# A gated recurrence: the mixing row in SBUF instead of PSUM

## What was changed

The mixing row is allocated as an SBUF tile of its own; before it was the first 48 columns of a PSUM bank. It has the same shape, type, element order, writers (two activations of ScalarE) and readers (two scans of VectorE).

```diff
         bank_memory = pb("bank_memory")
         memory = bank_memory[:, 0:MEMORY * G]
-        mix_row = pb("bank_mix")[:, 0:MIX * G]
+        mix_row = sb("mix", [P, MIX * G], fp32)[:, :]
```

## The program it belongs to

```python
def step(h, x_t):
    fused = sigmoid(concatenate([x_t, h], axis=-1) @ w_W + w_b)
    hidden_state, output_state = split(fused, 2, axis=-1)     # reset gate, update gate
    memory_state = x_t @ wx_W + wx_b + hidden_state * (h @ wh_W + wh_b)
    h_new = output_state * h + (1.0 - output_state) * tanh(memory_state)
    return h_new, h_new
# out = x + all h_new; x is 8 x 512 x 256, h is 8 x 256, w_W is 512 x 512, wx_W and wh_W are 256 x 256
```

## The kernel as it stood

| | |
|---|---|
| time, median of 3 runs | 894.09 us (892.11 to 894.84) |
| profiled execution: its own time | 894.82 us |
| profiled execution: span of the trace | 892.7 us |
| TensorE matmul busy | 799.5 us, 90% |
| VectorE busy | 528.1 us, 59% |
| ScalarE busy | 383.9 us, 43% |
| GpSimd busy | 235.2 us, 26% |
| mean granted TensorE clock | 0.513 of full speed |

### One profiled run, no edit

One profiled execution on the slowest core, in us unless ns is written; L12 is line 12 of the kernel. 1 busy time (PEld: TensorE's weight loads), 2 busy tenths in 40 slices (PEclk: granted clock), 3 DMA queues, 4 the chain that ended last, 5 costly groups with the idle time before them and its releaser, 6 DMA issues.

```text
span 892.7 us, 51482 instructions
## 1 busy us (share of the span) xinstructions
PE 799.5 (90%) x20806; PEld 718.6 (80%) x20806; DVE 528.1 (59%) x2720; ACT 383.9 (43%) x2185; POOL 235.2 (26%) x1047
## 2 busy tenths in 40 slices
PE   3999999999999999999999999999999999999997
PEld 2888888888888888888888888888888888888887
DVE  5565655655656556556555555566555555565565
ACT  3444444444444444444444444444444444444443
POOL 3222222222222222222222222222222222222222
PEclk9555555555555555555555555555555555555555
DMA  2000000000000000000000000000000000000000
GB/s 92 3 12 12 12 12 0 12 12 12 12 12 0 12 12 12 12 0 12 12 12 12 12 0 12 12 12 12 6 6 12 12 12 12 0 12 12 12 6 6
DMA packets 10231, 10.26 MB, mean 11 GB/s; under 512 B 1264, under 2 KB 9712, under 8 KB 10224
## 3 DMA queue, kind: packets, MB, share of 16 engines
q1 hardware_dynamic: 9936, 10.10, 3.6%
q10 hardware_dynamic: 288, 0.07, 0.0%
HBM read 5.97 MB, written 4.19 MB: 11 GB/s over the span
## 4 chain that ended last, share of the span: by engine, by line
PE 62%; DVE 16%; ACT 15%; issue 5%; DMA 1%; SPq 0%; POOL 0%; ACTq 0%; POOLq 0%; DVEq 0%
PE bank_r L487 29%; PE bank_z L487 18%; DVE highs L389 15%; PE bank_c L499 14%; ACT bank_mix L294 10%; ACT bank_mix L298 5%; DMA wi<-w_input 1%; DVE wi L374 0%; DVE tops L330 0%; PE bank_c L446 0%; PE bank_z L446 0%; PE bank_r L446 0%; SPq L186 0%; ACT wi L273 0%; SPq L177 0%
## 5 line engine op out<-in xcount | busy, mean ns | idle before, releaser
L487 PEld LDWEIGHTS bank_r<-highs,ws 128*128 128x128 f16 x4096 | 148.3, 105 | 155.4 <-DVE highs L389 155.4
L384 DVE TENSOR_TENSOR_SCAN bank_memory<-reset_row,bank_c 128x48 f32<-128x48 f32 x512 | 134.4, 263 | 217.3 <-ACT reset_row L290 217.3
L487 PE MATMUL bank_r<-highs,ws 128*128 128x8 f16 x4096 | 191.7, 170 | 75.0 <-DVE highs L389 36.3
L245 POOL TENSOR_TENSOR unscaled<-carry,shrink 128x16 f32<-128x16 f32 x512 | 114.1, 223 | 547.5 <-DVE carry L391 547.5
L316 ACT ACTIVATE carry<-carry 128x16 f32<-128x16 f32 x512 | 116.5, 228 | 206.4 <-DVE carry L391 200.8
L389 DVE TENSOR_TENSOR_SCAN highs<-bank_mix,carry 128x48 f16<-128x48 f32 x512 | 131.8, 257 | 120.0 <-ACT bank_mix L298 120.0
L487 PE MATMUL bank_z<-highs,ws 128*128 128x8 f16 x4096 | 181.6, 168 | 0.0
L290 ACT ACTIVATE reset_row<-bank_r 128x16 f32<-128x16 f32 x512 | 98.3, 192 | 160.2 <-PE bank_r L487 160.2
L487 PEld LDWEIGHTS bank_z<-highs,ws 128*128 128x128 f16 x4096 | 148.8, 104 | 0.0
L499 PE MATMUL bank_c<-pairs,ws 128*128 128x16 f16 x2048 | 143.8, 191 | 0.0
L294 ACT ACTIVATE bank_mix<-bank_z 128x16 f32<-128x16 f32 x512 | 86.0, 168 | 126.9 <-PE bank_z L487 126.9
(11 more groups left out here) (73 smaller groups left out, 817.3 us busy)
## 6 DMA issues: line engine op xcount, KB each, us to landing
X<-x SPq DMA_DIRECT2D x33, 128.0 KB, 2.1
y<-X SPq DMA_DIRECT2D x32, 128.0 KB, 1.7
ws<-w_state SPq DMA_DIRECT2D x2, 384.0 KB, 3.7
wi<-w_input SPq DMA_DIRECT2D x2, 384.0 KB, 6.0
bias<-bias ACTq DMA_DIRECT2D x1, 64.0 KB, 4.2
h_sb<-h ACTq DMA_DIRECT2D x1, 8.0 KB, 3.6
```

Of the source, the lines that this page charges most:

```text
L245: nc.gpsimd.tensor_tensor(unscaled[:, new, :], state(new), state_shrink.broadcast_to([P, G]), ALU.mult).then_inc(unscaled_ready, 1)
L384: nc.vector.tensor_tensor_scan(memory, reset_row[:, :], memory_sums(par, sg), 0.0, ALU.mult, ALU.add).then_inc(memory_ready, 1)
L487: last = nc.tensor.matmul(step_sums(gate, par, sg, o), weights(ws, part, kc, gate, o), half_columns(half, q, kc), start=False, stop=True, ...
```

## Measured

New time over old: 1.0165, so slower.

With the mixing row in SBUF the kernel takes 908.5 us (908.18 to 909.32, 4 runs), against 894.3 us before. The ratio is 1.0165, with a 95% interval of 1.0147 to 1.0183: the change makes the kernel slower by some 1.6%. The profiled execution took 908.18 us with a span of 906.1 us, 13.4 us more than the span of before.

The account below looks back on a forecast made before the run. The prediction took one serial chain per time step, about 1.70 us, 512 times, as the bound. 894.1 + 12.3 us for the tanh's SBUF write made 906.4 us; a few ns back from the scan gave 905 us, range 880 to 910.

Parts of the forecast that it names:

- main term: The tanh ahead of the first scan: writing SBUF takes it from 168 to 192 ns, 24 ns a step, 12.3 us.
- the 49 ns: First scan: 257 ns against about 208 for 48 elements; put down to its slower pace per element, which the change leaves alone.
- the strongest rival: The 49 ns are the PSUM operand's price: scan about 208 ns, 25 ns a step gained, 881 us; any faster result 0.27.
- The sigmoid grows too, but the tanh overlaps its tail.: ScalarE's two activations filling the mixing row: the sigmoid's longer SBUF write adds nothing, only the tanh's 24 ns a step counts.
- A few ns given back by the scan: First scan, now reading the row from SBUF: a small gain that takes the sum from 906.4 to 905 us.
- under the matmuls: The other scan and the copies on VectorE: they finish under the matmuls and stay as they are; no size given.
- nothing ends later than the first scan: End of each step's chain: the tanh's tail and then the first scan, 0.27 us, are on the path in full.

## Looking back

### Why the prediction was right

The prediction forecast 905 us, slower, in 880 to 910 us; 908.5 us were measured. Its direction and its main term were right. Three smaller steps were not, and the time lies 1.5 us inside the upper end of a range that was wide on the other side.

**The main cause.** ScalarE's tanh, which releases VectorE's scan in every step, takes 192 ns when it writes SBUF and 168 ns when it writes PSUM. Those 24 ns stand on the path 512 times: 12.3 us more idle time ahead of the scan (120.0 us before, 132.3 us after), out of a measured 14.2 us. The prediction took this term from an activation of the same shape that already wrote SBUF and took 192 ns. With only the writes moved to SBUF, and the scans reading a constant row in PSUM, the kernel took 905.0 us and the wait ahead of the scan was the full 132.3 us; with only the reads moved it took 894.8 us, the time of before. The Trainium skill says, in ScalarE: Activation LUTs, section "Step-by-step: what each stage is for", that ScalarE reaches PSUM with less latency than SBUF; the two rows, 168 and 192 ns, agree.

**The read gives nothing back.** The prediction held that reading the row from PSUM cost the scan nothing, and that the 49 ns by which it was longer than 48 plain elements were its slower pace. The first was shown: the scan takes 258 ns from SBUF and 257 ns from PSUM, so the strongest rival, 881 us through a cheaper read, fell. Of the second it was shown that the 49 ns belong to the scan and not to PSUM: a plain product of the same PSUM and SBUF operands takes 208 ns, as worked out from 166 ns for 2 elements and 280 ns for 128. Whether they are a pace per element or a fixed part was not tried, as all scans have 48 elements. The Trainium skill says, in DVE: opcode table, instruction layouts, handler registers and perf-mode slots, section 6, that the built-in scan runs at half throughput; 257 against 208 ns agrees in direction. As an estimate from that and from the 0.9 ns per element between the 2-element and the 128-element rows, 48 elements would take 43 ns more; measured were 49. In Perfetto Trace Analysis, section "Optimizing Scalar/DVE Operations", the Trainium skill gives VectorE an access overhead of about 60 ns on SBUF and about 125 ns on PSUM. For a scan with one operand in SBUF anyway, these runs don't show that difference, and the measurement decides.

**"The sigmoid grows too, but the tanh overlaps its tail."** That step was wrong as an explanation, though not in the sum. With the sigmoid alone writing SBUF and the tanh still going from PSUM to PSUM, the tanh went from 168 to a median of 187 ns, and the kernel took 902.8 us, 7.9 us more. A tanh that happened to start later was shorter by as much, so that its end kept its distance from the sigmoid's end. With the tanh alone in SBUF it was 905.9 us, 11.2 us more; with both 905.0 us. The two delays overlap, so counting the tanh's 24 ns once was right.

**"A few ns given back by the scan", and other work "under the matmuls".** These steps failed. The prediction took 1.4 us off its own sum of 906.4 us for a cheaper read; nothing was given back, and a step grew by 26.8 ns, not 24. It also held that nothing ends later than the first scan and that the second scan is hidden. It isn't: with the first scan replaced by a product 49 ns shorter, the kernel gained only 33 ns a step. That is as much as the low half's subtraction behind the second scan came earlier (406 ns after the start of the first, against 439 ns), because the second scan then took 246 ns instead of 231. So the way over the second scan and the low half ends last. The chain of waits named the first scan alone. The 3 ns a step beside the tanh's 24 lie on that way: in the changed kernel the subtraction starts 442 ns after the start of the first scan, and the tanh 1503 ns after it, against 1499 ns.

**What stays open.** With only the writes in SBUF the kernel took 905.0 us, 3.5 us less than the whole change. With the row written to one SBUF tile and the scans reading another, constant one, it took 908.9 us. So the extra time comes when writes and reads are both in SBUF. The two scans are then 1 and 2 ns longer (258 and 233 ns, against 257 and 231 with the writes alone moved). But with the reads alone moved they took 258 and 232 ns, the subtraction started at 442 ns too, yet the tanh started at 1500 ns and the kernel was not slower. Why it costs time only together with the writes, and where the rest of these 7 ns a step lies, is not settled.

### What to carry to other kernels

In a serial chain of small instructions, price a move between SBUF and PSUM for each engine and each direction from rows of the same kernel that already do it, and count it once, on the way that ends last: here ScalarE's write cost 24 ns and VectorE's read nothing. When the output of one of two back-to-back activations is moved, look at the other as well, as its end can move too. Before counting a shorter instruction in full, look for a second way, which the chain of waits may not name, and at the instruction behind it: a first scan 49 ns shorter gave 33 ns a step, as the second took 15 ns longer.

### What the runs showed of the hardware that was not expected

- An activation that writes SBUF delays the one behind it, even when that one reads and writes PSUM: 187 ns (median) instead of 168 ns, at a start about 80 ns after it, and its end stays about 76 ns behind the end of the first. Which part of the engine does this was not tried.
- The second of two back-to-back scans took 246 ns behind a plain product and 231 ns behind a scan, with the same operands and shape.
- The granted TensorE clock made no clear difference to this kernel. Thirteen executions of the kernel before had spans of 892.3 to 892.9 us at a mean granted clock of 1.0 (2.4 GHz) and of 892.4 to 892.9 us at about 0.513 (the lower level, 1.2 GHz, for nearly the whole span). The changed kernel had 906.4 us at 1.0, and 906.1 to 906.4 us at 0.513. The kernel with only the writes in SBUF had 904.5 us at 1.0 and 902.3 to 902.9 us at the lower level, from a single execution at 1.0. The rows of the 8-column matmuls read 168 ns in both, though the profile models where a matmul ends. Here are the changed kernel's at 0.513 and then, at 1.0, those of the kernel with only the writes in SBUF:

```profile
L487 PE MATMUL bank_z<-highs,ws 128*128 128x8 f16 x4096 | 181.6, 168 | 0.0
```

```profile
L490 PE MATMUL bank_z<-highs,ws 128*128 128x8 f16 x4096 | 181.6, 168 | 0.0
```
